# Frame encoder of an eight-layer network: another order of its items on ScalarE, VectorE and TensorE, and two queries' products on GpSimd

### What is the reference?

```python
win = x_clean[:, jnp.clip(idx, 0)] * valid[None, :, :, None]
h = win.reshape(B * P, K, D) @ w_in + b_in          # K = 10, D = 64, 4 heads of 16
h = h + _sinusoidal_pe(K, D_MODEL)[None]
for l in range(N_LAYERS):                           # 2
    hn = _layernorm(h, ln1_g[l], ln1_b[l])
    qkv = hn @ wqkv[l] + bqkv[l]
    q, k, v = jnp.split(qkv, 3, axis=-1)
    ...
    scores = jnp.einsum('nqhd,nkhd->nhqk', q, k) / jnp.sqrt(jnp.asarray(dh, h.dtype))
    attn = jax.nn.softmax(scores + causal, axis=-1)
    o = jnp.einsum('nhqk,nkhd->nqhd', attn, v).reshape(N, K, D_MODEL)
    h = h + o @ wo[l] + bo[l]
    hn = _layernorm(h, ln2_g[l], ln2_b[l])
    h = h + jax.nn.gelu(hn @ w1[l] + b1[l], approximate=False) @ w2[l] + b2[l]
z = h[:, -1] @ w_out + b_out
```

### What was edited?

Each engine's order within a slot is another one, the lookahead of the items changes with it, and `inv` gets two buffers. The products of queries 8 and 9, with keys and with values, go to GpSimd. The residual is squared, normalised and scaled in its own slot. The scores of the last layer come after the scaling of the residual. ScalarE copies the transposes XT before the exponentials, and takes KV0 only after `last_values` of the sequence before. The diff, cut to its core:

```diff
+    ON_POOL = (8, 9)
-        SLOTS = range(-2, NB + 2)
-        STATS = range(-1, NB + 2)
+        SLOTS = range(-3, NB + 2)
+        STATS = range(-3, NB + 1)
+        stat = lambda s: START + s + 4
-        STEPS = (("HT", -2), ("KV0", -2), ("KV1", -2), ("XT", -1), ("Q0", 1), ("H0", -1), ("H1", -1), ("H2", -1), ("Q1", 1),
-                 ("Q2", 1), ("E", 2), ("OT", 0))
+        STEPS = (("H0", -1), ("H1", -1), ("H2", -1), ("E", 3), ("OT", 0), ("HT", -1), ("Q0", 2), ("Q1", 2), ("XT", 0), ("Q2", 2),
+                 ("KV0", -1), ("KV1", -1))
+        inverse = lambda n, f: inv[:, (f - 3, f, f + 1)[n] % 2, n, :]
...
         @block.gpsimd
+            for f in range(NB):
+                u = f % 2
+                pool.wait_ge(products_made, START + f + 1)
+                for q in ON_POOL:
+                    ins = query_products(nc.gpsimd, q, u)
+                ins.then_inc(pool_scores, 1)
+                pool.wait_ge(values_open, START + f + 1)
+                for q in ON_POOL:
+                    ins = value_products(nc.gpsimd, q, u)
+                ins.then_inc(pool_values, 1)
...
         @block.tensor
-                    if is_seq(s - 1):
-                        if what == "H2":
-                            second(s - 1, range(8), (0,))
-                        elif what == "Q1":
-                            second(s - 1, range(8), (1,))
-                        elif what == "Q2":
-                            second(s - 1, (8, 9), (0, 1))
-                if is_seq(s):
-                    residual(s)
+                    if what == "E" and is_seq(s - 1):
+                        second(s - 1, range(8), (0,))
+                        second(s - 1, range(8), (1,))
+                        second(s - 1, (8, 9), (0, 1))
+                    if what == "OT" and is_seq(s):
+                        residual(s)
...
         @block.scalar
+                    act.wait_ge(last_done, START + f)      # in the copies of KV0 and KV1
...
+                steps(s, ("H0", "H1", "H2", "E", "OT"))
                 if is_seq(s - 1):
-                    square_residual(s - 1)
+                    square_output(s - 1)
+                if is_seq(s):
+                    square_residual(s)
                 if s in STATS:
+                    act.wait_ge(inverted, stat(s - 1))
                     nc.scalar.copy(root[0:1, 0, 0:1], core.eps[0:1, 0:1]).then_inc(squared, 1)
-                steps(s, ("HT",))
+                steps(s, ("HT", "Q0"))
                 if s in STATS:
-                    act.wait_ge(summed, START + s + 2)
+                    act.wait_ge(summed, stat(s))
                     nc.scalar.activation(root[:, :, :], var[:, :, :], ACT.Sqrt, bias=core.eps[0:NT, 0:1], scale=1.0 / D).then_inc(
                         rooted, 1)
-                    act.wait_ge(inverted, START + s + 2)
-                steps(s, ("KV0", "KV1", "XT"))
-                if is_seq(s):
-                    act.wait_ge(centered, START + s + 1)
-                    nc.scalar.activation(e[:, :, :, :], e[:, :, :, :], ACT.Exp, scale=float(HD) ** -0.5).then_inc(exp_done, 1)
-                steps(s, ("Q0",))
+                steps(s, ("Q1", "XT"))
                 if is_seq(s - 2):
                     act.wait_ge(centered2, START + s - 1)
                     nc.scalar.activation(s2[:, :, 0:K], s2[:, :, 0:K], ACT.Exp, scale=float(HD) ** -0.5).then_inc(exp2_done, 1)
-                steps(s, ("H0", "H1", "H2", "Q1", "Q2", "E", "OT"))
-                if is_seq(s - 1):
-                    square_output(s - 1)
+                if is_seq(s + 1):
+                    act.wait_ge(centered, START + s + 2)
+                    nc.scalar.activation(e[:, :, :, :], e[:, :, :, :], ACT.Exp, scale=float(HD) ** -0.5).then_inc(exp_done, 1)
+                steps(s, ("Q2", "KV0", "KV1"))
```

More of the change, by code:

```diff
@@ L2598, in window_encoder @@
         sq = sb("sq", [NT, 3, K, D])
-        var, root, inv = (sb(n, [NT, 3, K]) for n in ("var", "root", "inv"))
+        var, root, inv = sb("var", [NT, 3, K]), sb("root", [NT, 3, K]), sb("inv", [NT, 2, 3, K])
         oT, x2T, h2T = (sb(n, [128, WIDE]) for n in ("oT", "x2T", "h2T"))
@@ L2614, in window_encoder @@
         freed = [sem(f"freed{n}") for n in range(3)]
-        squared, summed, rooted, inverted = (sem(n) for n in ("squared", "summed", "rooted", "inverted"))
-        products_made = sem("products_made")
-        biased, centered, exp_done, o_ready = (sem(n) for n in ("biased", "centered", "exp_done", "o_ready"))
+        squared, summed, rooted, inverted, last_done = (
+            sem(n) for n in ("squared", "summed", "rooted", "inverted", "last_done"))
+        products_made, values_open = sem("products_made"), sem("values_open")
+        biased, pool_scores, centered, exp_done, pool_values, o_ready = (
+            sem(n) for n in ("biased", "pool_scores", "centered", "exp_done", "pool_values", "o_ready"))
         wo_made, x2_ready, w2_made, h2_ready, centered2, exp2_done = (
@@ L2648, in wait_taken, with query_products, value_products @@
             eng.wait_ge(freed[place[item] % 3], START + place[item] // 3 + 1)
-        def query_products(q, u):
+        def query_products(eng, q, u):
             to = prod[:, first_pair(q) * D:first_pair(q + 1) * D].rearrange("p (k f) -> p k f", f=D)
-            return nc.vector.tensor_tensor(to, qk[:, u, 0:q + 1, D:2 * D], bc(qk[:, u, q, 0:D], q + 1, 1), ALU.mult)
-        def value_products(q, u):
+            return eng.tensor_tensor(to, qk[:, u, 0:q + 1, D:2 * D], bc(qk[:, u, q, 0:D], q + 1, 1), ALU.mult)
+        def value_products(eng, q, u):
             to = prod[:, first_pair(q) * D:first_pair(q + 1) * D].rearrange("p (h f k) -> p h f k", h=NH, f=HD)
-            return nc.vector.tensor_tensor(to, v[:, u, :, 0:q + 1].rearrange("p (h f) k -> p h f k", h=NH),
+            return eng.tensor_tensor(to, v[:, u, :, 0:q + 1].rearrange("p (h f) k -> p h f k", h=NH),
                                      bc(e[:, q, :, 0:q + 1], HD, 2), ALU.mult)
@@ L2811, in take @@
                 elif what in ("Q0", "Q1", "Q2"):
-                    i, u = int(what[1]), f % 2
+                    i, u, by = int(what[1]), f % 2, inverse(0, f)
+                    act.wait_ge(inverted, stat(f - 3))
                     for k in range(4 * i, min(4 * i + 4, K)):
                         at = k // 2 % 2 * 3 * D
-                        nc.scalar.activation(qk[:, u, k, :], pair[0:NT, k % 2, at:at + 2 * D], ACT.Copy, scale=inv[:, 0, k:k + 1])
+                        nc.scalar.activation(qk[:, u, k, :], pair[0:NT, k % 2, at:at + 2 * D], ACT.Copy, scale=by[:, k:k + 1])
                         ins = nc.scalar.activation(v[:, u, :, k], pair[0:NT, k % 2, at + 2 * D:at + 3 * D], ACT.Copy,
-                                                   scale=inv[:, 0, k:k + 1])
+                                                   scale=by[:, k:k + 1])
                 elif what in ("OT", "XT", "HT"):
@@ L2925, in score_products @@
                 for q in range(K):
-                    ins = query_products(q, f % 2)
+                    if q not in ON_POOL:
+                        ins = query_products(nc.vector, q, f % 2)
                 ins.then_inc(products_made, 1)
             def spreads(s):
-                dve.wait_ge(squared, START + s + 2)
+                dve.wait_ge(squared, stat(s))
                 nc.vector.tensor_reduce(var[:, :, :], sq[:, :, :, :], AX, ALU.add).then_inc(summed, 1)
             def invert(s):
-                dve.wait_ge(rooted, START + s + 2)
-                nc.vector.reciprocal(inv[:, :, :], root[:, :, :]).then_inc(inverted, 1)
+                dve.wait_ge(rooted, stat(s))
+                nc.vector.reciprocal(inv[:, s % 2, :, :], root[:, :, :]).then_inc(inverted, 1)
             def scale_residual(f):
-                dve.wait_ge(inverted, START + f + 3)
+                dve.wait_ge(inverted, stat(f))
                 if f:
@@ L2942, in scale_residual @@
                     ins = nc.vector.tensor_tensor(x2[:, par::2, :], bW[0:NT, par, 0:NP * D].rearrange("p (j f) -> p j f", f=D),
-                                                  bc(inv[:, 1, par::2], D, 2), ALU.mult)
+                                                  bc(inverse(1, f)[:, par::2], D, 2), ALU.mult)
                 ins.then_inc(x2_ready, 1)
@@ L2960, in contexts @@
                 for q in range(K):
+                    if q == ON_POOL[0]:
+                        dve.wait_ge(pool_values, START + f + 1)
                     ins = nc.vector.tensor_reduce(
@@ L2985, in last_scores @@
                 wait_taken(dve, "KV1", f)
-                own_done(nc.vector.scalar_tensor_tensor(out=q2[:, :], in0=q2[:, :], scalar=inv[:, 2, K - 1:K], in1=bq2[:, :],
+                own_done(nc.vector.scalar_tensor_tensor(out=q2[:, :], in0=q2[:, :], scalar=inverse(2, f)[:, K - 1:K], in1=bq2[:, :],
                                                         op0=ALU.mult, op1=ALU.add))
@@ L2992, in last_scores @@
```

(29 more changed lines are left out.)

### Where does the old version spend its time?

The page is one execution under the profiler, slowest core; times in us unless marked ns, Lnnn a source line. Parts: engine busy times, 40 slices in busy tenths (PEclk is TensorE's granted clock), DMA queues, the critical chain, the costliest instruction groups (busy, mean ns, idle before and its releaser), DMA issues. The chain is left out here.

```text
span 8804.4 us, 88841 instructions
## 1 busy us (share of the span) xinstructions
PE 6051.3 (69%) x27714; PEld 4354.8 (49%) x27714; DVE 5115.3 (58%) x10701; ACT 3651.5 (41%) x9940; POOL 1153.7 (13%) x1212
## 2 busy tenths in 40 slices
PE   6888888888778882629997093647775666665456
PEld 5666766666556661516665082334443333433323
DVE  7999999999233332053335013238887666666746
ACT  4555565555323330112222022436665566566200
POOL 0000000000000006610001771000000000000375
PEclk6555565655555555555555555558887555555555
DMA  1000000000000001410000150000000000000022
GB/s 23 1 1 1 1 1 1 1 1 1 1 1 0 0 0 43 105 41 0 0 0 33 27 149 31 0 3 1 1 1 3 0 0 0 0 0 0 20 61 82
DMA packets 161165, 139.76 MB, mean 16 GB/s; under 512 B 95663, under 2 KB 140402, under 8 KB 158926
## 3 DMA queue, kind: packets, MB, share of 16 engines
q1 hardware_dynamic: 130990, 110.86, 4.5%
q0 software_dynamic: 29856, 25.02, 1.3%
HBM read 94.20 MB, written 41.11 MB: 15 GB/s over the span
## 5 line engine op out<-in xcount | busy, mean ns | idle before, releaser
L2780 PE MATMUL L0t_bW<-L0t_w,L0t_hidden 128*124 128x64 f32 (+1 forms) x2560 | 522.5, 386 | 120.8 <-ACT L0t_hidden L2825 120.8
L2780 PEld LDWEIGHTS L0t_bW<-L0t_w,L0t_hidden 128*124 128x124 f32 x2560 | 482.0, 290 | 185.2 <-ACT L0t_hidden L2825 132.8
L2337 ACT ACTIVATE L2f_probs<-L2f_probs,L2f_negmax 124x124 f32<-124x124 f32 x1024 | 316.4, 388 | 95.2 <-DVE L2f_negmax L2414 94.7
L2815 ACT ACTIVATE L0t_qk<-L0t_bP,L0t_inv 124x128 f32<-124x128 f32 x640 | 241.4, 377 | 274.3 <-PE L0t_bP L2728 273.9
L1412 ACT ACTIVATE L3a_probs<-L3a_probs,L3a_negmax 124x124 f32<-124x124 f32 x512 | 196.4, 385 | 254.0 <-DVE L3a_negmax L1480 254.0
L360 ACT ACTIVATE L1a_probs<-L1a_bS,L1a_negmax 124x124 f32<-124x124 f32 x512 | 178.3, 375 | 289.0 <-DVE L1a_negmax L395 289.0
L3083 POOL MEMSET L0z_xT<- 1x496 f32 x2 | 1.0, 506 | 2231.4 <-POOLq L60 2231.3
L2948 DVE TENSOR_REDUCE L0t_score<-L0t_prod 124x4 f32<-124x64 f32 (+9 forms) x640 | 289.7, 512 | 2.2
L2658 DVE TENSOR_TENSOR L0t_prod<-L0t_v,L0t_e 124x64 f32<-124x64 f32 (+9 forms) x640 | 286.1, 520 | 3.5 <-ACT L0t_e L2870 3.5
L2653 DVE TENSOR_TENSOR L0t_prod<-L0t_qk 124x64 f32<-124x64 f32 (+9 forms) x640 | 284.2, 516 | 2.2
L2961 DVE TENSOR_REDUCE L0t_o<-L0t_prod 124x64 f32<-124x64 f32 (+9 forms) x640 | 278.3, 508 | 0.1
(11 more groups left out here) (798 smaller groups left out, 16453.1 us busy)
## 6 DMA issues: line engine op xcount, KB each, us to landing
L1f_w<-in_L1f_w SPq DMA_DIRECT2D x188, 128.0 KB, 2.1
L3f_w<-in_L3f_w SPq DMA_DIRECT2D x93, 195.0 KB
L0f_w<-in_L0f_w SPq DMA_DIRECT2D x140, 128.0 KB, 2.1
L1f_sorted<-L1f_zeros SPq DMA_DIRECT2D x4, 1527.5 KB, 10.8
L1f_xs<-L1f_sorted SPq DMA_DIRECT2D x47, 130.0 KB, 2.5
L0f_sorted<-L0f_zeros SPq DMA_DIRECT2D x4, 1137.5 KB, 8.4
L0f_xs<-L0f_sorted SPq DMA_DIRECT2D x35, 130.0 KB, 2.4
L0t_frames<-in_L0t_frames SPq DMA_DIRECT2D x8, 532.0 KB, 13.6
```

Of the source, the lines that this page charges most:

```text
L2337: ins = nc.scalar.activation(p, p, ACT.Exp, bias=negmax[:, s % 2, n, e:e + 1])
L2780: mm = nc.tensor.matmul(region(k), hidden[:, k % 2, m, cols(k // 2)], w2[:, m, 0:width(k)], start=False, stop=(m == 1), skip_group_check=True)
L2815: nc.scalar.activation(qk[:, u, k, :], pair[0:NT, k % 2, at:at + 2 * D], ACT.Copy, scale=inv[:, 0, k:k + 1])
```

### How long did it take before?

| | before |
|---|---|
| median of 3 runs | 8824.83 us (8824.64 to 8825.79) |
| profiled execution | 8806.3 us |
| its span | 8804.4 us |
| TensorE busy over the span | 6051.3 us (69%) |
| VectorE busy | 5115.3 us (58%) |
| ScalarE busy | 3651.5 us (41%) |
| GpSimd busy | 1153.7 us (13%) |

### What happened to the run time?

Change in run time: +1.6%.

The changed kernel takes 8968.17 us (median of 4 runs, 8959.93 to 8975.01), the kernel before 8825.31 us on the same chip (4 runs): a ratio of 1.0161, 95% interval 1.0143 to 1.0178. It is 143 us slower. The profiled execution took 8975.01 us, its span is 8973.1 us.

The account below looks back on a forecast made before the run. The prediction took a loop through bank bW, closing each 33.5 us frame encoder slot, as the bound. Its terms, 4.1 + 1.8 - 2.5 = +3.4 us a slot over 64 sequences, about +218 us, gave 9040 us, range 8850 to 9130.

Parts of the forecast that it names:

- the late GELU: On ScalarE, GELU stands behind the KV copies that wait for last_values: 11.4 us after scaling's end, 4.1 us more a slot.
- Sqrt behind the copies of Q0: On ScalarE, Sqrt stands behind the products of Q0 and their copies: an estimated 1.8 us added on the loop.
- the stretch from GELU to the next residual: On the loop, Q1 and Q2 leave the part between GELU and residual: 2.5 us a slot back.
- the products taken off VectorE: Products of queries 8 and 9 leave VectorE: 3.1 us a slot, mostly in its slack.
- the sum: Frame encoder slot: 4.1 + 1.8 - 2.5 = +3.4 us, over 64 sequences about +218 us.
- The strongest way to the other side: Waits overlap with TensorE's other products, slot falls to some 30.5 us, about 8630 us; chance of faster 0.19.

### Why was the prediction right in sign and mechanism and too large in size?

The main cause of the loss: each sequence's GELU and inverse root were put behind work of other sequences in the order of ScalarE and VectorE, and both stand on a loop that takes one whole slot (residual, squares, inverse root, scaling, first product, GELU, second product, next residual, all through one PSUM bank pair). A slot is one turn of the pipeline, which moves each sequence on by one stage. With both put forward again the changed kernel ran at 0.9855 times the time of the kernel before instead of 1.0161.

The loop cut at four points, in a slot at the low clock (the transposes OT are those of the attention output, the last step ahead of the residual). First the lines of before, then the one that ends the slot after:

```profile
998.89 2.15 DVE L2931 TENSOR_REDUCE L0t_var<-L0t_sq 124x30 f32<-124x1920 f32 x1 [1.37 <-ACT L0t_root L2860]
...
1011.11 2.37 ACT L2825 ACTIVATE L0t_hidden<-L0t_bP,L0t_b 128x496 f32<-128x496 f32 x4
...
1026.14 1.29 PE L2711 MATMUL L0t_bP<-ident,L0t_o 124*128 124x124 f32 x5
...
1033.67 2.15 DVE L2931 TENSOR_REDUCE L0t_var<-L0t_sq 124x30 f32<-124x1920 f32 x1 [1.38 <-ACT L0t_root L2860]
```

```profile
1055.22 2.15 DVE L2947 TENSOR_REDUCE L0t_var<-L0t_sq 124x30 f32<-124x1920 f32 x1 [0.39 <-ACT L0t_root L2879]
```

| stretch (us) | before | after | change | forecast |
|---|---|---|---|---|
| end of scaling to GELU | 1003.79 to 1011.11: 7.3 | 1024.10 to 1035.67: 11.6 | +4.3 | +4.1 |
| GELU to transposes OT | 1011.11 to 1026.14: 15.0 | 1035.67 to 1047.67: 12.0 | -3.0 | -2.5 |
| OT to sums of squares | 1026.14 to 1033.67: 7.5 | 1047.67 to 1055.22: 7.5 | 0 | 0 |
| sums of squares to end of scaling | 998.89 to 1003.79: 4.9 | 1017.19 to 1024.10: 6.9 | +2.0 | +1.8 |
| slot | 34.8 | 38.0 | +3.2 | +3.4 |

The same cut in the mean of the fifty middle slots, also for the changed kernel with Sqrt put forward, with GELU put forward, and with both:

| stretch (us) | before | after | Sqrt forward | GELU forward | both |
|---|---|---|---|---|---|
| end of scaling to GELU | 7.3 | 11.6 | 11.6 | 8.3 | 8.2 |
| GELU to transposes OT | 14.0 | 10.9 | 10.6 | 10.8 | 10.7 |
| OT to sums of squares | 7.6 | 7.5 | 7.4 | 7.4 | 7.4 |
| sums of squares to end of scaling | 4.9 | 6.4 | 5.0 | 6.8 | 5.0 |
| slot | 33.8 | 36.3 | 34.5 | 33.4 | 31.4 |

- That the late GELU adds 4.1 us held. ScalarE may overwrite the second layer's keys and values only when VectorE has finished `last_values` of the sequence before; GELU stands behind these copies. With two buffers for these, the first layer's maxima ahead of the last layer's scores, and the copies ahead of the last layer's exponential (three edits made together), GELU started 8.3 us after the scaling and the time fell by 1.9% of the kernel before. That is the shorter chain and not the clock: the stretch takes 11.6 us in each of the fifty slots of the changed kernel, with a granted clock of 0.50 to 0.65 in it, and at most 8.35 us with GELU put forward, at 0.50 to 0.80.
- GELU also pays for a change of table. The Trainium skill, page "ScalarE: Activation LUTs", section "What ACT_TABLE_LOAD costs", puts a switch at about 2.66 us, drain included. In this trace the switch costs 1.3 us: the last copy ends at 1034.35, the load runs from 1034.37 for 1.28 us, and GELU starts at 1035.67. The measurement decides.
- That Sqrt behind the copies of Q0 adds 1.8 us held in a slot at the low clock, with 2.0 us: moved ahead of them, it brought that slot from 38.0 to 36.2 us and the time down by 1.04%. In the mean it adds 1.5 us, as two slots in eight, those behind a rise of the clock, take 5.0 us from the sums of squares to the end of scaling and not 6.9.
- That the stretch from GELU to the next residual would shorten by the products of Q1 and Q2 held as well, with 3.0 us instead of 2.5. It is what is left, less 0.9 us by which GELU still starts later than before, when the other two are undone: 1.45% faster than before.
- That the products taken off VectorE lie mostly in its slack held as far as it was tested, and their size was taken too high: 3.1 us a slot, where 2.8 us were saved. Moved to GpSimd alone, in the old order, they changed nothing (ratio 1.0008, 0.9992 to 1.0024), but two other VectorE instructions grew by 2.1 us there, so that only some 0.7 us a slot were tested. Put back on VectorE in the changed order, they cost 0.7%, 0.7 us in the mean slot: there a part of them was on the loop. In the changed kernel VectorE is busy for 28.5 us of a slot instead of 31.2 and waits 6.6 us for the second product, in a slot at the low clock, instead of 1.6 us.
- The step that failed in size is the sum: 3.4 us times 64 sequences, 218 us, against 143 measured. The 3.4 us were read in one slot at the low clock, where the trace after shows 3.2. But the granted clock rises in some slots of both kernels: before, to slots of 31.7 to 33.4 us, and after, two slots in eight take 33.0 and 30.9 us at a clock of 0.79 and 0.72. Over the fifty middle slots the mean grows by 2.5 us, from 33.8 to 36.3: 4.3 for GELU (forecast 4.1), 1.5 for Sqrt (forecast 1.8), less 3.1 for Q1 and Q2 (forecast 2.5) and 0.1 behind OT. Times 64 the 2.5 us are 160 us, and from the first to the last sums of squares the stage is 151 us longer.
- The strongest way to the other side, in which TensorE's other products fill the waits and the slot falls to some 30.5 us, did not come: TensorE's busy time fell with the pace, from 1289 to 1156 us of 1540. Only without the two late steps did the slot come near it, with 31.4 us in the mean. There the transposes OT wait for VectorE in 33 of some 49 slots, so that VectorE, busy for 28.6 us of the slot, is itself on the loop.

What stays open: why the clock rises when it does, and how long the stretch from GELU to OT would be with GELU put forward at the lower clock level throughout, which no slot of those runs shows (they show up to 11.4 us, at 0.59). Whether GpSimd's products add to the gain with both steps put forward was not run.

### What carries over to other kernels?

Before work is taken off the busiest engine or reordered, look for the loop that passes through every engine once per turn, here by way of one accumulator bank, and cut a slot of the timeline at its points; the change is worth what it adds or takes between two points. VectorE's busy share of 92% did not mean that its work set the slot; once the late steps were gone, the loop waited for VectorE in two slots of three. In the order of each engine, what stands on that loop goes ahead of copies for a later sequence. A single buffer that makes one engine's copy wait for another's last read can pull everything behind that copy onto the loop.

### What did the runs show of the hardware?

GpSimd's products hold up VectorE. With the products on GpSimd in the old order, they ran beside `last_values`, and a product of two SBUF operands of 124x40 took 1.24 us instead of 0.20, one of 124x704 took 1.97 us instead of 0.86. One slot of that kernel, VectorE and then GpSimd (x2 is both products of GpSimd):

```profile
1002.44 1.24 DVE L3017 TENSOR_TENSOR L0t_s<-L0t_s,L0t_inv 124x40 f32<-124x40 f32 x1
1003.71 0.18 DVE L3018 RECIPROCAL L0t_sums<-L0t_s 124x4 f32<-124x4 f32 x1
1003.81 1.97 DVE L3019 TENSOR_TENSOR L0t_prod<-L0t_v,L0t_s 124x704 f32<-124x704 f32 x1
...
1006.88 4.35 DVE L2977 TENSOR_REDUCE L0t_o<-L0t_prod 124x64 f32<-124x64 f32 x10
...
1002.25 2.78 POOL L2660 TENSOR_TENSOR L0t_prod<-L0t_v,L0t_e 124x576 f32<-124x576 f32 x2 [13.74 <-DVE L0t_sums L3051]
```

Each of the two lost about 1.1 us. GpSimd's pair ran from 1002.25 to 1005.03: the first of the two ends near the middle of it, at 1003.68, and the second ends 0.75 us after it, at 1005.78. GpSimd lost nothing: its products with values take 1.41 us each in the mean here as in the changed kernel, where they run beside reductions. The reciprocal between them, with one operand, kept its 0.18 us. In the changed kernel GpSimd's products run beside reductions, which have one operand, and the sums over the products with values keep their pace: ten reductions in 4.36 us against 4.35 before. The Trainium skill, page "SBUF — State Buffer", section "Who interferes with whom", says that a VectorE instruction with two SBUF inputs contends with a GpSimd instruction that reads SBUF, and that one with at most one SBUF input, outside the two-port modes, doesn't; the durations above agree.

The granted clock of TensorE moved with the order of the work: 0.58 in the window 300:1840 before, 0.59 after, 0.67 with GELU early and 0.71 with Sqrt early as well, though TensorE's busy share in these windows went from 84% to 75%, 75% and 76%. In the changed kernel one slot in eight is at 0.79 on average and the next at 0.72, so that both levels, 1.2 and 2.4 GHz, occur in them, after five slots of 37.9 to 38.0 us at 0.54 to 0.59.
